# The causal mask of an attention stage, added on VectorE instead of by a matmul

## The chip, the cores and the metric

One core of a Trainium2 chip runs the whole program. The metric is the device time of one execution in microseconds (us). Three runs of the kernel before the change took 4382.16, 4383.40 and 4383.41 us; the median, 4383.4 us, is the number to be predicted for the changed kernel. Kernels are compared by their medians on the same chip.

## The reference

Input x is (4, 1024, 512) in float32. The block computes

```python
xn = layernorm(x)
s = attention(xn, Wq, Wk, Wv, Wo)     # 16 query heads, 4 key/value heads, head size 128, rotary with xpos scale
g = silu(moe(xn, gate_w, w1, w2, w3)) # 8 experts, top 2
return x + s * g
```

What matters here is inside the attention: scores = q k^T / sqrt(128); scores above the diagonal are set to minus infinity; softmax over the keys; times v; times Wo. All is float32. The kernel reaches that precision by splitting each operand into a high and a low part (float32r) and adding three products: high*high, high*low, low*high.

## The kernel before, in words

The program has three stages that follow each other: routing (up to some 0.1 ms), the experts, and the attention, which begins near 2090 us of the span and runs to its end. The change touches only the last.

**Loops of the attention.** A round `it` is one batch entry and one group of four query heads with their key/value head: 4 batches times 4 groups, 16 rounds. In a round there are 8 query tiles i = 0 to 7 of 128 rows. Tile i meets keys 0 to (i+1)*128, so its score rows are 128*(i+1) wide: at most 1024, in two PSUM banks. Each of the four heads h of a tile takes one such row block; heads 0 and 2 use the buffer `p_s[0]`, heads 1 and 3 use `p_s[1]`.

**The software pipeline.** `step(it, i)` is written once for each engine, with the same parts in the same order, and every engine takes its own instructions strictly in that order. Step i holds: the transposes and products with v of tile i-1 (`turn`, `use`), the output projection of tile i-2 (`wo_part`), the q and k/v projections of tile i+1 (`q_part`, `kv`), the scores of heads 2 and 3 of tile i, and, last, the scores of heads 0 and 1 of tile i+1. So "the start of step i" comes right behind the scores of heads 0 and 1 of tile i. `slot_plan` spreads the parts over the slots between two products with v.

**The score path of one head.** TensorE (`scores`, L1291 to L1312) issues three matmuls for every 512 columns (L1308). In the block that holds the diagonal, a fourth matmul (L1311) multiplies an identity by a 128x128 mask of 0 and -1e30 and so adds the mask to the last 128 columns in PSUM. `scored` is then raised. VectorE (`maximum`, L1535) waits for it and reduces the row to its negated maximum; `maxed` releases ScalarE (`exp`, L1428), which computes exp with that bias and its sum. Then VectorE inverts the sum (`invert`, L1542) and GpSimd scales the probabilities (`norm`, L1186).

**What else VectorE does in a step, in its order:** `keep_p` (L1549, the low part of transposed probabilities; TensorE's `use` waits for it), `invert`, in step 2 `split_wo` (four L1578), the rotary products `rope_q` and `rope_k` (L1513, L1517), the maxima of heads 2 and 3, more `keep_p`, in step 6 `split_qkv` (four L1573, the weights of the next round), `keep_qk` (L1559; TensorE's `scores` of head 0 waits for the k part, `a_ktl`), `accumulate` (L1569), `keep_o` (L1564), and last the maxima of heads 0 and 1 of the next tile.

**What else ScalarE and GpSimd do.** ScalarE makes the high parts in the same places: `keep_p` (L1441), `keep_qk` (L1426), `keep_v` (L1419), `split_wo` (L1461), `split_qkv` (L1454). GpSimd adds the two rotary products (`add`, L1193 and L1196; TensorE's `turn_qk`, L1284, waits for that) and splits v (`split_v`, L1206 and L1208).

**Gather steps.** Once for each batch, from step 3 of its fourth round to step 2 of the round behind it, 8 steps in a row also combine the expert output: GpSimd gathers two tiles by an indirect DMA (L1221), VectorE mixes them (L1584, L1586), ScalarE applies silu (L1465, with its own table load), and VectorE gates and adds (`gate`: L1594, L1597, L1598) behind the maxima of heads 0 and 1. There are 4 times 8 such steps; the other 96 are called regular here. The last round also has a tail of steps without scores.

Of the kernel before, what the change touches and what calls it, by code (L numbers as in the profile page):

```python
# [23 lines left out]
ALU = mybir.AluOpType  # L24
# [3 lines left out]
P = 128  # L28
# [934 lines left out]
def stage_attention(nc, x, wq, wk, wv, wo, tables, out, sc, early):  # L963
# [15 lines left out]
    with ExitStack() as ctx:  # L979
        def sb(name, shape, dt=F32):  # L980
            return ctx.enter_context(nc.sbuf_tensor(name, shape, dt))

        def sem(name):
            return ctx.enter_context(nc.semaphore(name))

        def bank(name, n=512):
            return ctx.enter_context(nc.psum_tensor(name, [P, n], F32))

        ident = sb("a_ident", [P, P])
        ident_r = sb("a_ident_r", [P, P], F32R)  # L990
        mask = sb("a_mask", [P, P])
        mask_r = sb("a_mask_r", [P, P], F32R)
# [33 lines left out]
        p_s = [bank(f"a_ps{n}", 1024) for n in range(2)]  # L1026
# [13 lines left out]
        q_roped, k_roped, q_added, k_added = sem("a_q_roped"), sem("a_k_roped"), sem("a_q_added"), sem("a_k_added")  # L1040
        v_hi, v_split = sem("a_v_hi"), sem("a_v_split")
        qk_turned, qk_hi, qk_lo = sem("a_qk_turned"), sem("a_qk_hi"), sem("a_qk_lo")
        scored, maxed, exped = sem("a_scored"), sem("a_maxed"), sem("a_exped")
        inverted, normed = sem("a_inverted"), sem("a_normed")
        p_turned, p_hi, p_lo, p_used = sem("a_p_turned"), sem("a_p_hi"), sem("a_p_lo"), sem("a_p_used")
        o_hi, o_lo = sem("a_o_hi"), sem("a_o_lo")
# [6 lines left out]
        block = ctx.enter_context(nc.Block())  # L1053

        def count(it, i):

            return STEPS * it + i
# [7 lines left out]
        def begun(it, i, n=1):  # L1065

            return not isinstance(it, int) or count(it, i) >= n
# [180 lines left out]
        def _(pe):  # L1248
# [42 lines left out]
            def scores(it, i, h):  # L1291

                t4 = 4 * count(it, i)
                if h == 0:
                    pe.wait_ge(qk_lo, 2 * count(it, i) + 2)
                if i == STEPS // 2 and h == 1:
                    pe.wait_ge(v_kept, count(it, i))
                    pe.wait_ge(k_roped, count(it, i))
                dst = p_s[h % 2]
                if h >= 2 or begun(it, i):  # L1300
                    pe.wait_ge(exped, t4 + h - 1)
                width = (i + 1) * P
                for a in range(0, width, 512):
                    b = min(a + 512, width)
                    diagonal = b == width
                    parts = ((qth, kth), (qth, ktl), (qtl, kth))
                    for n, (q, k) in enumerate(parts):
                        last = nc.tensor.matmul(dst[:, a:b], q[:, h, :], k[:, a:b],  # L1308
                                                start=(n == 0), stop=(n == 2 and not diagonal))
                    if diagonal:  # L1310
                        last = nc.tensor.matmul(dst[:, b - P:b], ident_r[:, :], mask_r[:, :], start=False, stop=True)  # L1311
                last.then_inc(scored, 1)  # L1312

            def turn(it, i, k):
# [41 lines left out]
            def step(it, i, val=True, cur=True, nx=True, wo=True, c=None):  # L1356
# [8 lines left out]
                for k, names in enumerate(plan):  # L1365
                    for d in range(DC):
                        if f"q{d}" in names:
                            q_part(nit, ni, d, m_free)
                    if "kv" in names and KV_ASIDE[ni]:
                        kv(nit, ni)  # L1370
                    if "s2" in names:
                        scores(it, i, 2)
                    if "kv" in names and not KV_ASIDE[ni]:
                        kv(nit, ni)
                    if "s3" in names:
                        scores(it, i, 3)
                    for h in range(2):
                        if f"w{h}" in names:
                            wo_part(wit, wi, h, nx, ni)
                    if k < tiles - 1:  # L1380
                        use(pit, pi, k)
                    if k + 2 < tiles:
                        turn(pit, pi, k + 2)
# [8 lines left out]
                if nx:  # L1392
                    scores(nit, ni, 0)
                    scores(nit, ni, 1)
# [114 lines left out]
        def _(dve):  # L1509
# [24 lines left out]

            def maximum(it, i, h):  # L1535
                dve.wait_ge(scored, 4 * count(it, i) + h + 1)
                nc.vector.tensor_reduce(nmax[i % 2][:, h:h + 1], p_s[h % 2][:, 0:(i + 1) * P], AX_X, ALU.max,  # L1537
                                        negate=True).then_inc(maxed, 1)

# [60 lines left out]
            def step(it, i, val=True, cur=True, nx=True, wo=True, c=None):  # L1600
# [13 lines left out]
                for k, names in enumerate(plan):  # L1614
                    if f"q{DC - 1}" in names:
                        rope_q(nit, ni)
                    if "kv" in names and KV_ASIDE[ni]:
                        rope_k(nit, ni)
                    if "s2" in names:
                        maximum(it, i, 2)  # L1620
                    if "kv" in names and not KV_ASIDE[ni]:
                        rope_k(nit, ni)
                    if "s3" in names:
                        maximum(it, i, 3)
                    if k + 2 < tiles:
                        keep_p(pit, pi, k + 2)
                    for d in range(DC):
                        if split[d] == k and nx_round(it):
                            split_qkv(it + 1, d)
# [10 lines left out]
                if nx:  # L1640
                    maximum(nit, ni, 0)
                    maximum(nit, ni, 1)
# [15 lines left out]
def build(nc, x, wq, wk, wv, wo, gate_w, w1, w2, w3, tables, out):  # L1658
    with ExitStack() as ctx:
        sc = Scratch(nc, ctx)  # L1660
        stage_route(nc, x, gate_w, sc)
        early = Early(nc, ctx)
        stage_experts(nc, w1, w2, w3, wq, wk, wv, tables, sc, early)
        stage_attention(nc, x, wq, wk, wv, wo, tables, out, sc, early)
# [26 lines left out]
```

## Time and profile before

| | |
|---|---|
| median of the runs | 4383.4 us |
| the profiled execution's own time | 4377.99 us |
| its span (first to last instruction) | 4376.2 us |
| granted TensorE clock, mean over the span | 0.984 |
| busy share of the span: PE, DVE, ACT, POOL | 95%, 56%, 43%, 21% |

Engines are PE (TensorE), PEld (its weight loads, which overlap the matmuls), DVE (VectorE), ACT (ScalarE), POOL (GpSimd). A time line gives, for each instruction or run of equal ones, its start and its length in us, the line of the kernel, what it writes and reads, and, in brackets, how long its engine had been idle before it and what ended that. PE's lengths overlap: a matmul's record contains its way through the array, so the spacing of two starts, not the length of a record, is what one costs.

### The profile page before, as it was taken

To read this page: it belongs to the slowest core of one execution; us is meant where nothing else is said; L and a number is where in the kernel's file an instruction comes from. 1 tells how busy PE (TensorE), PEld (TensorE's weight loads), DVE (VectorE), ACT (ScalarE), POOL (GpSimd) and SP (SyncE) were. 2 spreads that over 40 slices of the span, in tenths; PEclk is the share of its full clock that TensorE was granted. 3 is DMA by queue.
4 is the path that set the end of the run, shared out by engine and by line. 5 is a ranking of instruction groups with operands and counts; after the bars stand their busy time and mean duration, and the time that the engine had idled before them with its cause. 6 is when DMAs were issued, how large, how long until landed. Compare 5 with 4: busy or idle time off the path is not lost.

```text
span 4376.2 us, 65137 instructions
## 1 busy us (share of the span) xinstructions
PE 4138.8 (95%) x21938; PEld 3553.4 (81%) x21938; DVE 2434.2 (56%) x4360; ACT 1879.8 (43%) x3872; POOL 938.2 (21%) x1315
## 2 busy tenths in 40 slices
PE   4699999999999999999899998999989999899997
PEld 4588888888889999999788887888878888787885
DVE  7534444343435445544566666666666666766566
ACT  2333333333334444444444455444554444544444
POOL 5200000000000000000333343323333333323333
PEclk9799999999999999999999999999999999999999
DMA  7553333333334444444200022000130001200001
GB/s 261 197 177 115 110 116 114 115 111 105 109 114 158 146 146 146 158 146 146 76 25 10 24 70 86 25 10 24 59 97 11 24 18 62 83 27 25 16 24 63
DMA packets 302630, 388.24 MB, mean 89 GB/s; under 512 B 14096, under 2 KB 205584, under 8 KB 302480
## 3 DMA queue, kind: packets, MB, share of 16 engines
q1 hardware_dynamic: 282080, 331.02, 23.4%
q0 software_dynamic: 11520, 37.76, 2.9%
q10 hardware_dynamic: 8880, 17.56, 1.0%
q8 instruction: 82, 1.34, 0.1%
q14 instruction: 68, 0.56, 0.0%
HBM read 327.76 MB, written 58.53 MB: 88 GB/s over the span
## 4 chain that ended last, share of the span: by engine, by line
PE 41%; DVE 4%; issue 4%; ACT 2%; DMA 1%; POOL 0%; DVEq 0%; ACTq 0%; POOLq 0%; SPq 0%
PE a_ps L1308 9%; PE a_po L1334 8%; PE a_pm L1258 7%; PE a_pm L1351 6%; PE a_ppt L1322 5%; PE a_pm L1273 3%; PE a_ps L1273 1%; PE a_ppt L1284 1%; PE a_ps L1311 1%; DMA a_yg<-expert_out,a_idx 1%; DVE a_nmax L1537 1%; ACT a_wh L1454 1%; DVE a_wl L1573 0%; DVE a_ptl L1549 0%; DVE a_yg L1594 0%
## 5 line engine op out<-in xcount | busy, mean ns | idle before, releaser
L788 PE MATMUL e_up<-e_xth,e_up_hi 128*128 128x512 f32 (+1 forms) x2128 | 764.9, 359 | 4.7 <-DVE e_xtl L879 4.7
L788 PE MATMUL e_up<-e_xtl,e_up_hi 128*128 128x512 f32 (+1 forms) x2128 | 763.6, 359 | 0.0
L788 PE MATMUL e_up<-e_xth,e_up_lo 128*128 128x512 f32 (+1 forms) x2128 | 763.6, 359 | 0.0
L887 DVE TENSOR_TENSOR e_h<-e_up,e_gate 128x512 f32<-128x512 f32 (+1 forms) x266 | 163.8, 616 | 1057.4 <-ACT e_gate L838 1057.4
L838 ACT ACTIVATE e_gate<-e_up 128x512 f32<-128x512 f32 (+1 forms) x266 | 143.1, 538 | 1124.1 <-PE e_up L788 1124.1
L1186 POOL TENSOR_SCALAR a_prob<-a_prob,a_recip 128x896 f32<-128x896 f32 (+7 forms) x512 | 395.8, 785 | 971.4 <-DVE a_recip L1542 970.5
L1549 DVE TENSOR_TENSOR a_ptl<-a_ppt,a_pth 128x512 fp32r<-128x512 f32 x576 | 385.7, 686 | 329.1 <-ACT a_pth L1441 329.1
L1441 ACT ACTIVATE a_pth<-a_ppt 128x512 fp32r<-128x512 f32 x576 | 331.2, 596 | 526.7 <-PE a_ppt L1322 526.7
L1431 ACT ACTIVATE a_prob<-a_ps,a_nmax 128x896 f32<-128x896 f32 (+7 forms) x512 | 379.2, 742 | 293.5 <-DVE a_nmax L1537 293.0
L788 PEld LDWEIGHTS e_up<-e_xth,e_up_hi 128*128 128x128 f32 x2128 | 399.9, 188 | 54.9 <-issue 5.1
L788 PEld LDWEIGHTS e_up<-e_xth,e_up_lo 128*128 128x128 f32 x2128 | 400.0, 188 | 48.9
L788 PEld LDWEIGHTS e_up<-e_xtl,e_up_hi 128*128 128x128 f32 x2128 | 399.9, 188 | 43.8
L1537 DVE TENSOR_REDUCE a_nmax<-a_ps 128x1 f32<-128x896 f32 (+7 forms) x512 | 375.2, 749 | 41.0 <-PE a_ps L1311 34.8
L749 POOL COPY e_idx<-slots 128x4 int32 x20 | 4.0, 201 | 1758.0 <-PE e_up L773 1757.2
L801 PE MATMUL e_py<-e_down_hi,e_hth 128*128 128x512 f32 (+1 forms) x938 | 369.2, 394 | 2.9 <-DVE e_htl L893 2.9
L801 PE MATMUL e_py<-e_down_hi,e_htl 128*128 128x512 f32 (+1 forms) x938 | 366.7, 391 | 0.0
L801 PE MATMUL e_py<-e_down_lo,e_hth 128*128 128x512 f32 (+1 forms) x938 | 365.5, 390 | 0.0
L1322 PE MATMUL a_ppt<-a_ident,a_prob 128*128 128x128 f32 x2304 | 331.4, 275 | 14.9 <-issue 13.2
L872 DVE TENSOR_TENSOR e_up_lo<-e_raw,e_up_hi 128x512 fp32r<-128x512 f32 x540 | 336.5, 684 | 11.1 <-ACT e_up_hi L823 11.0
L1308 PE MATMUL a_ps<-a_kth,a_qth 128*128 128x512 f32 (+3 forms) x768 | 282.1, 367 | 48.7 <-DVE a_ktl L1559 48.5
L1322 PEld LDWEIGHTS a_ppt<-a_ident,a_prob 128*128 128x128 f32 x2304 | 272.4, 141 | 63.4 <-issue 14.2
L823 ACT ACTIVATE e_up_hi<-e_raw 128x512 fp32r<-128x512 f32 x540 | 295.0, 623 | 16.9 <-DMA e_raw<-in_L_ffn_w 16.9
(252 smaller groups left out, 8488.2 us busy)
## 6 DMA issues: line engine op xcount, KB each, us to landing
e_raw<-in_L_ffn_w SPq DMA_DIRECT2D x405, 512.0 KB, 3.8
a_raw<-in_L_attn_Wq SPq DMA_DIRECT2D x16, 1024.0 KB, 5.1
a_raw<-in_L_attn_Wo SPq DMA_DIRECT2D x16, 1024.0 KB, 5.7
expert_out<-e_yo ACTq DMA_DIRECT2D x10, 1024.0 KB, 6.1
r_xin<-in_L_attn_x SPq DMA_DIRECT2D x8, 1024.0 KB, 7.6
xn_rows<-r_xn SPq DMA_DIRECT2D x8, 1024.0 KB, 5.3
xt_hi<-r_xth SPq DMA_DIRECT2D x8, 1024.0 KB, 12.8
xt_lo<-r_xtl SPq DMA_DIRECT2D x8, 1024.0 KB, 13.2
```

What stands on the lines that cost most here:

```text
L788: last = nc.tensor.matmul(p_up[m % 2][k][:, 0:n], ws[:, m % ROOM, k, d, :], xs[:, d, 0:blocks * P].rearrange("p (b t) -> p b t", t=P)[:, : ...
L801: last = nc.tensor.matmul(p_y[b][0:q, :], hs[m % 2][:, b * q:(b + 1) * q], ws[:, m % ROOM, :], start=(m == 0 and i == 0), stop=(m == MT - ...
L872: nc.vector.tensor_tensor(place(up_lo, down_lo, k, m), halves(k, n), place(up_hi, down_hi, k, m).bitcast(F32), ALU.subtract).then_inc(lo_d ...
L1186: nc.gpsimd.tensor_scalar(a, a, recip[i % 2][:, h:h + 1], 1.0, ALU.mult, ALU.mult).then_inc(normed, 1)
L1258: last = nc.tensor.matmul(p_m[:, :], a[:, d, t], w[:, d, 0:GROUP * HD], start=(d == 0 and n == 0), stop=(d == DC - 1 and n == 2))
L1308: last = nc.tensor.matmul(dst[:, a:b], q[:, h, :], k[:, a:b], start=(n == 0), stop=(n == 2 and not diagonal))
L1322: last = nc.tensor.transpose(p_pt[r % 2][:, h * P:(h + 1) * P], prob[i % 2][:, h, k * P:(k + 1) * P], ident[:, :])
L1334: last = nc.tensor.matmul(p_o[:, :], v[:, k, :], p[n % 2][:, :], start=(k == 0 and m == 0), stop=(k == i and m == 2))
L1431: nc.scalar.activation(prob[i % 2][:, h, 0:n], p_s[h % 2][:, 0:n], ACT.Exp, bias=nmax[i % 2][:, h:h + 1], accum_out=total[i % 2][:, h:h + ...
L1441: nc.scalar.activation(pth[n % 2][:, :], p_pt[r % 2][:, :], ACT.Copy).then_inc(p_hi, 1)
L1537: nc.vector.tensor_reduce(nmax[i % 2][:, h:h + 1], p_s[h % 2][:, 0:(i + 1) * P], AX_X, ALU.max, negate=True).then_inc(maxed, 1)
L1549: nc.vector.tensor_tensor(ptl[n % 2][:, :], p_pt[r % 2][:, :], pth[n % 2][:, :].bitcast(F32), ALU.subtract).then_inc(p_lo, 1)
```

## The change

The fourth matmul goes from `scores`. `maximum` gets a `tensor_tensor` add of the 128x128 mask, in place, to the last 128 columns of the score row in PSUM, a new semaphore `masked`, and a wait of VectorE on it ahead of the reduction. All four heads of all tiles are treated so. The float32r copies of the identity and the mask stay as they are, and so does TensorE's wait for them at the start.

```diff
--- before.py
+++ after.py
@@ -1040,7 +1040,7 @@
         q_roped, k_roped, q_added, k_added = sem("a_q_roped"), sem("a_k_roped"), sem("a_q_added"), sem("a_k_added")
         v_hi, v_split = sem("a_v_hi"), sem("a_v_split")
         qk_turned, qk_hi, qk_lo = sem("a_qk_turned"), sem("a_qk_hi"), sem("a_qk_lo")
-        scored, maxed, exped = sem("a_scored"), sem("a_maxed"), sem("a_exped")
+        scored, masked, maxed, exped = sem("a_scored"), sem("a_masked"), sem("a_maxed"), sem("a_exped")
         inverted, normed = sem("a_inverted"), sem("a_normed")
         p_turned, p_hi, p_lo, p_used = sem("a_p_turned"), sem("a_p_hi"), sem("a_p_lo"), sem("a_p_used")
         o_hi, o_lo = sem("a_o_hi"), sem("a_o_lo")
@@ -1302,13 +1302,10 @@
                 width = (i + 1) * P
                 for a in range(0, width, 512):
                     b = min(a + 512, width)
-                    diagonal = b == width
                     parts = ((qth, kth), (qth, ktl), (qtl, kth))
                     for n, (q, k) in enumerate(parts):
                         last = nc.tensor.matmul(dst[:, a:b], q[:, h, :], k[:, a:b],
-                                                start=(n == 0), stop=(n == 2 and not diagonal))
-                    if diagonal:
-                        last = nc.tensor.matmul(dst[:, b - P:b], ident_r[:, :], mask_r[:, :], start=False, stop=True)
+                                                start=(n == 0), stop=(n == 2))
                 last.then_inc(scored, 1)
 
             def turn(it, i, k):
@@ -1534,6 +1531,9 @@
 
             def maximum(it, i, h):
                 dve.wait_ge(scored, 4 * count(it, i) + h + 1)
+                block = p_s[h % 2][:, i * P:(i + 1) * P]
+                nc.vector.tensor_tensor(block, block, mask[:, :], ALU.add).then_inc(masked, 1)
+                dve.wait_ge(masked, 4 * count(it, i) + h + 1)
                 nc.vector.tensor_reduce(nmax[i % 2][:, h:h + 1], p_s[h % 2][:, 0:(i + 1) * P], AX_X, ALU.max,
                                         negate=True).then_inc(maxed, 1)
 
```

## Rows read from the trace of the kernel before

**Rows 1.** The page's head.
```profile
span 4376.2 us, 65137 instructions
```

**Rows 2.** Windows: from:to, then busy us of each engine, clock, DMA share, GB/s.
```profile
2115.00:4356.00 2241.00, 2127.75 (x12062) 1813.74 (x12061) 1452.32 (x2635) 1079.61 (x2321) 775.17 (x1146) 0.99 0.12 38
2936.60:3090.20 153.60, 150.00 (x872) 129.17 (x872) 96.50 (x178) 69.95 (x161) 47.52 (x70) 1.00 0.05 17
...
3130.70:3284.70 154.00, 137.75 (x758) 114.49 (x757) 105.63 (x195) 83.84 (x161) 59.77 (x92) 0.98 0.30 92
```

**Rows 3.** Groups by line and shape, attention: busy us, mean ns, idle before.
```profile
L1311 PE MATMUL a_ps<-a_mask_r,a_ident_r 128*128 128x128 f32 x512 | 121.2, 237 | 0.0
...
L1559 DVE TENSOR_TENSOR a_ktl<-a_ppt,a_kth 128x128 fp32r<-128x128 f32 x128 | 35.8, 280 | 0.3 <-ACT a_kth L1426 0.3
```

**Rows 4.** Waits of PE in the attention: in total, times, longest.
```profile
PE a_ps L1308 <- DVE a_ktl L1559: 48.5, 38, 4.2
PE a_pm L1351 <- DVE a_rs L1517: 27.3, 31, 1.6
```

**Rows 5.** Time line of PE around the mask matmul, tile 5, then tile 4.
```profile
3011.10 0.23 PE L1311 MATMUL a_ps<-a_mask_r,a_ident_r 128*128 128x128 f32 x1
3011.16 0.45 PE L1308 MATMUL a_ps<-a_kth,a_qth 128*128 128x512 f32 x1
...
3001.44 0.27 PE L1311 MATMUL a_ps<-a_mask_r,a_ident_r 128*128 128x128 f32 x1
3001.55 0.33 PE L1273 MATMUL a_pm<-a_wh,a_xth 128*128 128x256 f32 x1
```

**Rows 6.** Time line of DVE: two pairs with a wait on the first's semaphore.
```profile
3141.47 0.48 DVE L1584 TENSOR_SCALAR a_yg<-a_yg,a_wcol 128x512 f32<-128x512 f32 x1
3141.98 0.75 DVE L1586 SCALAR_TENSOR_TENSOR a_yg<-a_yg,a_wcol 128x512 f32<-128x512 f32 x1
...
3149.40 0.68 DVE L1594 TENSOR_TENSOR a_yg<-a_yg,a_acc 128x512 f32<-128x512 f32 x1
3150.19 0.69 DVE L1597 TENSOR_TENSOR a_xo<-a_xo,a_yg 128x512 f32<-128x512 f32 x1
```

**Rows 7.** Time line, regular step 0: DVE, then PE.
```profile
2938.70 1.29 DVE L1549 TENSOR_TENSOR a_ptl<-a_ppt,a_pth 128x512 fp32r<-128x512 f32 x2 [0.82 <-ACT a_pth L1441]
...
2939.72 0.39 PE L1334 MATMUL a_po<-a_pth,a_vh 128*128 128x512 f32 x1
```

**Rows 8.** Time line, regular step 1: POOL, then PE.
```profile
2960.75 1.29 POOL L1193 TENSOR_TENSOR a_qk<-a_rc,a_rs 128x512 f32<-128x512 f32 x1
...
2962.18 0.60 PE L1284 MATMUL a_ppt<-a_ident,a_qk 128*128 128x128 f32 x4
```

**Rows 9.** Time line, regular step 2: ACT, then PE.
```profile
2966.93 0.58 ACT L1431 ACTIVATE a_prob<-a_ps,a_nmax 128x384 f32<-128x384 f32 x1 [1.22 <-DVE a_nmax L1537]
...
2974.08 0.50 PE L1351 MATMUL a_pm<-a_woh,a_oth 128*128 128x512 f32 x1 [1.56 <-DVE a_rs L1517]
```

**Rows 10.** Time line, regular step 6: ACT, then PE.
```profile
3043.86 1.01 ACT L1431 ACTIVATE a_prob<-a_ps,a_nmax 128x896 f32<-128x896 f32 x1 [0.28 <-DVE a_nmax L1537]
...
3049.41 0.49 PE L1308 MATMUL a_ps<-a_kth,a_qth 128*128 128x512 f32 x1 [1.75 <-DVE a_ktl L1559]
```

**Rows 11.** Time line, gather steps 4, 5, 6, 1: ACT, then PE.
```profile
3141.58 0.80 ACT L1431 ACTIVATE a_prob<-a_ps,a_nmax 128x640 f32<-128x640 f32 x1 [0.71 <-DVE a_nmax L1537]
...
3152.02 0.50 PE L1334 MATMUL a_po<-a_pth,a_vh 128*128 128x512 f32 x1 [0.57 <-DVE a_ptl L1549]
...
3190.14 0.68 PE L1308 MATMUL a_ps<-a_kth,a_qth 128*128 128x512 f32 x1 [4.15 <-DVE a_ktl L1559]
...
3245.46 0.66 PE L1284 MATMUL a_ppt<-a_ident,a_qk 128*128 128x128 f32 x4 [2.48 <-POOL a_qk L1193]
```

**Rows 12.** Windows as in rows 2: behind two stalls of PE.
```profile
3190.00:3194.00 4.00, 3.85 (x10) 3.11 (x11) 2.10 (x4) 1.04 (x1) 0.22 (x1) 0.57 0.00 0
3048.00:3051.00 3.00, 1.59 (x8) 1.34 (x8) 2.48 (x6) 0.36 (x1) 2.01 (x2) 1.00 0.31 96
```

## The prediction

> **What bounds the kernel now.** I read the head of the page, then the windows, the groups by line, the waits of PE, and last the time lines of each kind of step. The span is 4376.2 us [rows 1]; the attention is the last 2241 us of it, and there PE is busy 2127.75 us at a clock of 0.99, DVE 1452.32 [rows 2]. A regular round takes 153.6 us, with PE busy 150.0 and DVE 96.5 (63%) [rows 2]. So in most of the attention PE issues without a break, and a matmul less is a gain at once. But it isn't so everywhere. PE waits 48.5 us for the low part of k ahead of the scores of head 0 and 27.3 us for the rotary product ahead of the output projection, in 38 and 31 places [rows 4]: places that come back in every round. There VectorE's work, or what it releases, sets the end, and there the change adds to it. The sum is a balance of these two kinds of places.
>
> **What is removed.** 512 matmuls and as many weight loads. Their records last 237 ns each, 121.2 us in all [rows 3], but that is the way through the array. By starts, the mask matmul takes 0.06 us behind blocks of 256 columns and more (3011.10 to 3011.16) and 0.11 us behind 128-column blocks (3001.44 to 3001.55) [rows 5]. Tiles 0 and 4 end in a 128-column block, so they have the 0.11. A round has 4*(2*0.11 + 6*0.06) = 2.3 us of it, 16 rounds 37 us. That is the most that can be won: 4346.
>
> **What is added.** 512 adds of 128x128 on VectorE and 512 waits of it on itself. No row of before shows a DVE operation that writes PSUM. The nearest is the 128x128 subtraction from PSUM, 0.280 us [rows 3]. For the wait: where DVE waits on its own previous instruction, the second starts 3141.98 - 3141.47 - 0.48 = 0.03 us behind the first's end in one pair and 3150.19 - 3149.40 - 0.68 = 0.11 us in the other, which waits for two things [rows 6]. So an add delays its reduction by 0.28 + 0.03 = 0.31 to 0.28 + 0.11 = 0.39 us. I take 0.34, nearer to the pair with one wait, as this one has one. `scored` comes one mask matmul earlier, which I count with the removed part. On DVE this is 4*8*0.34 = 11 us a round, from 63% to 70%: the engine has room, so only the places count where a reduction lies on the chain to PE.
>
> The Trainium skill ("VectorE: DVE Perf Modes", section "The DRAIN you can't avoid") says that a semaphore after each Vector operation costs nothing beyond the drain that is there anyway. By it the add would cost what it costs without a wait. Rows 6 speak against it by 0.03 to 0.11 us and more, as the first rival works out.
>
> **Regular rounds (12 of them), place by place.** Heads 0 and 1 of a tile are reduced at the start of a step, behind `keep_o`; then exp of head 0 stands ahead of `keep_p` on ScalarE, so one add (that of head 0) moves everything behind it. The add of head 1 runs beside ScalarE's work.
> - Step 0, start: the low part for the first product with v is written from 2938.70 to 2939.99, the first of the two being ready near 2939.39; PE uses it at 2939.72 [rows 7]. The margin is 0.27 us with 0.06 for the hand-over. The add takes 0.34, so PE is 0.07 us later than before, and the four 0.06 to 0.11 us of tile 0's heads 0 and 1 are lost in that wait. +0.07.
> - Step 1: exp of head 0, then the inverse, then GpSimd, which works without a pause up to the q sum, 2960.75 to 2962.04; PE transposes it at 2962.18 [rows 8]. Margin 0.08 with 0.05 for the hand-over. +0.26, and tile 1's masks win nothing.
> - Step 2: DVE's reduction releases exp at 2966.93; from there ScalarE and DVE (keep_p, the four L1578, rope) are one chain to 2974.08, where PE has stood for 1.56 us [rows 9]. +0.34, tile 2's masks win nothing.
> - Step 3: a wait of PE for the k projection's way round, free of the adds, eats the mask of head 3 only.
> - Step 6: the reduction of head 3 stands between two of the L1573. Exp of head 3 waits for it (0.28 us) and the weights' high parts wait behind exp, up to the low part of k and PE's stall of 1.75 us at 3049.41 [rows 10]. +0.34, and tile 6's last mask wins nothing.
> - Everything else is covered by PE's own stream: the starts of steps 4 to 7 have margins of 0.4 us and more at their first product with v, of which add and masks take nearly all; if that cover fails it costs up to 0.1 us each.
> Kept savings: tile 0 heads 2 and 3, 0.22; tile 3 three heads, 0.18; tile 4, 0.44; tile 5, 0.24; tile 6 three heads, 0.18; tile 7, 0.24: together 1.50. Added: 0.07 + 0.26 + 0.34 + 0.34 = 1.01. A regular round wins 0.49, twelve win 5.9 us.
>
> **Gather steps (8 for each batch).** DVE is fuller here, and the gate follows the maxima of heads 0 and 1, ahead of `keep_p`. So PE waits at its first product with v: 0.57 us at 3152.02 in step 5 [rows 11]. For wide tiles head 1's scores come 0.2 us behind head 0's reduction, so of two adds 0.26 to 0.36 us come through; for tile 0 I take 0.45. Tiles 4, 5, 6, 7, 0: 0.32 + 0.36 + 0.32 + 0.26 + 0.45 = 1.7. At the ends of steps 3, 4 and 6 the reduction of head 3 releases exp (ScalarE had waited 0.71 us at 3141.58 [rows 11]), behind it the table load, silu and the parts of q and k: 3*0.34 = 1.0. Step 1: the gate behind two short maxima releases the gather, and PE stands 2.48 us for GpSimd at 3245.46 [rows 11]; both adds come through (0.68), and behind it the adds of heads 2 and 3 before exp and silu (0.6): 1.3. Step 2: both adds ahead of the gate, 0.6. Against this, 0.8 us of masks are kept. Sum +3.8 us; three full sets 11.4, the last one, which runs into the tail, about 1.7. Together 13.
>
> **The rest.** The first steps of round 0, which are all waits, +1. The clock: it fell to 1.2 GHz after the stall of 4.15 us (0.57 in that window) and not after the one of 1.75 us [rows 12]. The stalls of steps 2 and 6 grow to about 2.1 us, that of gather step 1 to over 3. A clock of 0.57 over 4 us is (1 - 0.57)*4/0.5 = 3.4 us at half speed, so a fall costs up to 1.7 us of matmuls. I put in one more, 1.5.
>
> Sum: -5.9 + 13 + 1 + 1.5 = +9.6 us on the profiled execution's 4377.99, that is 4387.6. The median of the runs lies 5.4 us above that execution, so the forecast is 4393. With 0.31 us for the add the roughly 90 places give 3 us less, with 0.39 us 5 us more: 4390 to 4398 for this case.
>
> **Rivals.**
> 1. The wait costs nothing. Two DVE operations of 0.69 us with no wait between them take 1.29 together [rows 7], so the second starts 0.09 ahead of the first's end; a 128-column add without a wait would so cost 0.28 - 0.09 = 0.2 us. Then 0.2 stands for 0.34: 0.5 us less in a regular round, 1.7 in a set of gather steps; -12 + 7 + 1 = -4, so 4379. For it: the drain rule of the page named above. Against it: rows 6. Some other cover of the same size (a margin that I read too small) gives the same time: 4379 to 4388 is taken as this case.
> 2. The clock falls in the regular rounds too. The stalls of steps 2 and 6 pass from 1.75 to 2.1 us, 24 places; if 10 of them bring a fall at up to 1.7 us, it is +15: 4408. For it: the clock does fall after stalls in this stage [rows 12]. Against it: gather step 1 stood 2.48 us [rows 11], and the window of 154 us around it, with the fall of step 6 in it, kept 0.98 [rows 2].
> 3. The stalls swallow the adds. If exp and the parts behind it have slack that I don't see, the twelve rounds win 1.5 us each and the gather steps nothing: -18, so 4365. This is the faster side; against it the chains of rows 9 and 10 have no gap. That all 37 us are won (4346) I hold for excluded by rows 4.
>
> The change does what it says, as far as code goes; that an add which writes PSUM is much slower than one that writes SBUF is part of the range: at 0.45 us it would give 10 us more.
>
> **Numbers.** Forecast case 46%, of which seven tenths lie above the line below; rival 1 (and its kin) 25%; rival 2 or a dearer add 20%; rival 3 7%; 2% elsewhere. What a measurement can tell from no change is about 0.2%, 8.8 us: faster is under 4374.6, slower over 4392.2. Slower 0.32 + 0.20 = 0.52; same 0.14 + 0.25 + 0.01 = 0.40; faster 0.08. The range from 4378 to 4408 leaves out rival 3 and the far ends.
>
> **What would show it.** In the profile after: the add at 0.28 us and the reduction 0.03 to 0.11 us behind it (step "added"); PE's waits for `a_ktl` up by 12*0.34 + 4 or more, those for `a_rs` up by 12*0.5 (steps 2 and 6); a new wait of 0.3 us in every round at the first product with v of step 0 and at the q transposes of step 1; a regular round of 153.1 us in place of 153.6; a set of gather steps longer by 4 us. Fewer than 0.2 us of new waits in steps 1 and 2 would make it wrong on the faster side; a clock below 1 in step 6 of regular rounds, or new waits in steps 4, 5 and 7, on the slower.

## The result and the profile after

The changed kernel takes 4396.5 us (median of 11 runs, 4394.0 to 4400.2), the kernel before 4383.4 (11 runs, 4381.7 to 4391.9). The ratio is 1.0026, 95% interval 1.0017 to 1.0035: 13 us slower. The forecast of 4393 and its range hold the time. That is luck in good part, as the traces show: one term of the sum was 29 us too small, and 14 us went that no step of the working had seen.

The profiled execution took 4396.9 us. The page's head and its engines, to be held against [rows 1]:

```profile
span 4395.1 us, 64625 instructions
PE 4125.9 (94%) x21426; PEld 3512.3 (80%) x21426; DVE 2575.9 (59%) x4872; ACT 1883.1 (43%) x3872; POOL 941.6 (21%) x1315
```

Groups of VectorE by line and shape (busy us, mean ns, idle before), the new one and the widest reduction behind it:

```profile
L1535 DVE TENSOR_TENSOR a_ps<-a_ps,a_mask 128x128 f32<-128x128 f32 x511 | 148.7, 291 | 29.4 <-PE a_ps L1307 27.5
L1537 DVE TENSOR_REDUCE a_nmax<-a_ps 128x1 f32<-128x1024 f32 x64 | 78.4, 1225 | 2.2
```

PE's waits from the attention on (in total, times, longest), as in [rows 4]:

```profile
PE a_ps L1307 <- DVE a_ktl L1559: 57.6, 36, 4.6
PE a_pm L1348 <- DVE a_rs L1514: 39.2, 31, 2.5
PE a_ppt L1284 <- POOL a_qk L1193: 18.3, 17, 3.4
PE a_po L1331 <- DVE a_ptl L1549: 17.0, 19, 1.2
PE a_ppt L1319 <- issue: 5.1, 2, 2.7
```

The add takes 0.291 us, its reduction starts 2.2/64 = 0.034 us behind its end. The waits for the low part of k and for the rotary product, 48.5 and 27.3 us before [rows 4], are 57.6 and 39.2 now; the next two, for GpSimd's sum and for the low part of the probabilities, were 8.5 and 10.6. That is the mechanism of the prediction. The four grow by 37 us together, but PE was also relieved of 512 matmuls; whether more is at work has to be looked for in how fast PE works. Windows of after (columns as in [rows 2]: the clock is third from the end): a regular step 2, then step 7 of a round where the clock fell and of one where it did not:

```profile
2271.28:2287.26 15.98, 13.74 (x68) 11.69 (x67) 11.58 (x25) 7.16 (x18) 6.15 (x8) 0.89 0.31 98
...
2356.81:2379.48 22.67, 22.67 (x114) 18.95 (x115) 15.14 (x26) 9.40 (x18) 7.52 (x8) 0.92 0.14 46
3063.93:3085.09 21.16, 21.16 (x114) 17.71 (x115) 15.14 (x26) 9.39 (x18) 7.52 (x8) 1.00 0.16 50
```

The last two rows have the same 114 matmuls, all back to back, and differ by 1.51 us; the granted clock is 0.92 and 1.00. The same regular step 2 in the kernel before (a window of its trace):

```profile
2270.49:2284.54 14.05, 12.49 (x72) 10.95 (x71) 10.35 (x21) 7.16 (x18) 6.13 (x8) 1.00 0.35 110
```

What happens in such a step, here that of round 6, in the time line of after (start, length, engine, line; in brackets what the engine waited):

```profile
2979.89 0.29 DVE L1535 TENSOR_TENSOR a_ps<-a_ps,a_mask 128x128 f32<-128x128 f32 x1
2980.21 0.56 DVE L1537 TENSOR_REDUCE a_nmax<-a_ps 128x1 f32<-128x384 f32 x1
2980.80 0.58 ACT L1428 ACTIVATE a_prob<-a_ps,a_nmax 128x384 f32<-128x384 f32 x1 [1.56 <-DVE a_nmax L1537]
...
2987.96 0.51 PE L1348 MATMUL a_pm<-a_woh,a_oth 128*128 128x512 f32 x1 [2.25 <-DVE a_rs L1514]
...
2988.55 0.63 PE L1348 MATMUL a_pm<-a_woh,a_otl 128*128 128x512 f32 x1
2988.97 0.63 PE L1348 MATMUL a_pm<-a_woh,a_oth 128*128 128x512 f32 x1
```

ScalarE waits 1.56 us for the reduction, 1.22 before [rows 9]. PE stood 1.56 us at its place in this step [rows 9]; now it stands 2.25 us, and shortly behind it 512-column matmuls start 0.42 us apart (2988.55, 2988.97) instead of 0.23: the clock is at its lower level, 1.2 GHz, for some 3.4 us. Such a fall costs 1.5 to 1.6 us each time.

To add this up I measured every step as the time from the start of the first scores matmul of a tile to that of the next. The medians over the 12 regular rounds, where the clock did not fall (before; change as forecast; change as found; the forecast's terms are put into the steps thus bounded):

| step | before, us | forecast | found |
|---|---|---|---|
| 0 | 18.40 | -0.15 | -0.07 |
| 1 | 10.53 | +0.26 | +0.34 |
| 2 | 14.05 | +0.34 | +0.33, and 1.6 more by the clock in all 12 |
| 3 | 14.55 | -0.18 | -0.29 |
| 4 | 16.63 | -0.44 | -0.50 |
| 5 | 17.79 | -0.24 | -0.27 |
| 6 | 21.57 | +0.16 | +0.08 |
| 7 | 21.54 | -0.24 | -0.38, and 1.5 more by the clock in 7 of 12 |

Step 2's +0.33 without a fall is taken from after_warm below, since all of after's own have one. The attention grew by 19.4 us from the first of these starts to the last: the regular steps without the clock -8.7, the clock in them +30.9, the gather steps with the steps around them +9.9, the start and the last set +1.2, and -13.9 in two single steps: step 3 of rounds 13 and 14. These two took 20.55 and 21.83 us before and 14.25 after. A part of the trace of before that the prediction did not use shows where they come from: PE's waits that end with "issue", and its time line in step 3 of round 13.

```profile
PE a_ppt L1322 <- issue: 13.2, 4, 4.6
```

```profile
3965.26 1.97 PE L1322 MATMUL a_ppt<-a_ident,a_prob 128*128 128x128 f32 x8 [4.27 <-issue]
...
3967.46 0.63 PE L1258 MATMUL a_pm<-a_wl,a_xth 128*128 128x512 f32 x1
3967.89 0.63 PE L1258 MATMUL a_pm<-a_wh,a_xtl 128*128 128x512 f32 x1
```

PE waits 4.27 us for nothing that the profile shows ("issue"), and the clock is at its lower level behind it (0.43 us from start to start). Rounds 12 to 14 are one loop of their own in the code, and step 3 is the first of its body: these are the two jumps back. I take the waits to be for PE's own instructions and call them fetch waits; before_shifted below shows that they can go when nothing but the place of the code changes.

### The profile page after: what moved, and what is told of

It is laid out like the page before. It is cut to its first block, busy times and chain, and to the rows that moved or that the text cites. A ratio compares the mean times of both kernels' runs of the same rounds, so it can differ in the third digit from the quotient of the medians.

```text
span 4395.1 us, 64625 instructions
## 1 busy us (share of the span) xinstructions
PE 4125.9 (94%) x21426; PEld 3512.3 (80%) x21426; DVE 2575.9 (59%) x4872; ACT 1883.1 (43%) x3872; POOL 941.6 (21%) x1315
## 4 chain that ended last, share of the span: by engine, by line
PE 35%; DVE 6%; issue 5%; ACT 4%; POOL 1%; DMA 0%; DVEq 0%; ACTq 0%; POOLq 0%; SPq 0%
PE a_po L1331 8%; PE a_ps L1307 7%; PE a_pm L1348 6%; PE a_pm L1258 5%; PE a_ppt L1319 5%; PE a_pm L1273 3%; DVE a_nmax L1537 1%; PE a_ppt L1284 1%; DVE a_ptl L1549 1%; DVE a_ps L1535 1%; ACT a_prob L1428 1%; ACT a_pth L1438 1%; PE a_ps L1273 1%; ACT a_wh L1451 1%; ACT a_oth L1444 1%
## 5 line engine op out<-in xcount | busy, mean ns | idle before, releaser
L1537 DVE TENSOR_REDUCE a_nmax<-a_ps 128x1 f32<-128x896 f32 (+7 forms) x512 | 388.1, 758 | 17.4
L872 DVE TENSOR_TENSOR e_up_lo<-e_raw,e_up_hi 128x512 fp32r<-128x512 f32 x540 | 336.7, 685 | 10.2 <-ACT e_up_hi L823 10.2
L1307 PE MATMUL a_ps<-a_kth,a_qth 128*128 128x512 f32 (+3 forms) x768 | 279.3, 364 | 58.6 <-DVE a_ktl L1559 57.6
## 6 DMA issues: line engine op xcount, KB each, us to landing
xt_lo<-r_xtl SPq DMA_DIRECT2D x8, 1024.0 KB, 13.1
```

Of the source, the lines that this page charges most:

```text
L872: nc.vector.tensor_tensor(place(up_lo, down_lo, k, m), halves(k, n), place(up_hi, down_hi, k, m).bitcast(F32), ALU.subtract).then_inc(lo_d ...
```

## Experiments

Theory: the change shifts little by itself (regular rounds a little shorter, gather steps longer), and the loss is the clock, which falls behind stalls of PE that the adds on the chain lengthen. Rivals: the adds themselves cost the time; the wait of an add costs nothing; the clock falls because PE has less to do; the 14 us belong to the mask matmuls.

**before_again.** The kernel before once more.

> The kernel before, unchanged, profiled once more. The trace before the change had two waits of TensorE of 4.6 and 4.9 us in step 3 of rounds 13 and 14, put down to 'issue', that the changed kernel doesn't have (step 3 is 6.3 and 7.6 us longer there). If they belong to the kernel as built, they are here again, step 3 of these rounds takes 20 to 22 us, and 10 falls of the clock come between 2115 and 4110 us. If they are chance, step 3 takes 14.5 us in all of rounds 12 to 14, or the waits stand elsewhere.

Measured: 4386.4 us. Step 3 of rounds 13 and 14 took 22.22 and 20.90 us, so the long steps belong to this program and not to one execution. In regular rounds the clock fell twice, behind step 6's stall of 1.76 us, which it did not do in the first trace: the same stall has a fall behind it in one execution and none in the other.

**no_mask.** The mask is left out, on both engines.

```diff
-                    diagonal = b == width
...
-                                                start=(n == 0), stop=(n == 2 and not diagonal))
-                    if diagonal:
-                        last = nc.tensor.matmul(dst[:, b - P:b], ident_r[:, :], mask_r[:, :], start=False, stop=True)
+                                                start=(n == 0), stop=(n == 2))
```

> Neither the mask matmul nor the add: the causal mask is left out, and the rest is as before. My theory (the mask matmul costs 0.06 or 0.11 us by starts, and that is lost where TensorE waits): 20 to 28 us under before, about 4359, with regular steps 2 and 6 as long as before within 0.2 us and no more falls of the clock than before. Rival (every mask matmul is a gain): 37 us under before, 4346.

Measured: 4351.7 us, ratio 0.9932 (0.9915 to 0.9948), 30 us under the kernel before. That lies between my 4359 and the rival's 4346. Step by step the masks on TensorE cost 0.41, 0, 0, 0.29, 0.50, 0.38, 0.33, 0.42 us (steps 0 to 7 without falls): 2.3 us a round, and nothing at all in steps 1 and 2. The fetch waits are gone (14.26 and 14.28 us). And the clock falls, in 4 of 12 regular steps 2 and 8 of 12 steps 7, without a single add, where I had expected no more falls than before: less work for PE ahead of the stall makes the stall longer too.

Tile 5's four masks cost 0.38 us here and tile 7's 0.42, where 0.06 us each would make 0.24. What [rows 5] leave out is the start behind the next one, in the kernel before:

```profile
3011.45 0.40 PE L1308 MATMUL a_ps<-a_ktl,a_qth 128*128 128x512 f32 x1
3011.68 0.39 PE L1308 MATMUL a_ps<-a_kth,a_qtl 128*128 128x512 f32 x1
```

The 512-column matmul that begins 0.06 us behind the mask, at 3011.16, has its follower 0.29 us later, and the next comes 0.23 later, the usual distance. Where a product with v stands behind the mask, 126 times, the median of that distance is 0.284 us, and 0.231 without the mask. So three of the four masks of a wide tile, those ahead of a scores matmul or a product with v, cost 0.06 + 0.05 = 0.11 us. The fourth, ahead of the transposes, costs 0.06. Why the second part arises is not shown.

**add_and_matmul.** TensorE keeps the mask and VectorE adds it as well.

```diff
+                block = p_s[h % 2][:, i * P:(i + 1) * P]
+                nc.vector.tensor_tensor(block, block, mask[:, :], ALU.add).then_inc(masked, 1)
+                dve.wait_ge(masked, 4 * count(it, i) + h + 1)
```

> The add is made and the mask matmul kept (the mask is added twice). My theory: the add's 0.32 us shows in regular steps 1, 2 and 6 (0.25 to 0.35 us each) and in the gather steps (some 15 us in all), 27 us together, and the longer waits let the clock fall in steps 2 and 6 of regular rounds as in the changed kernel, some 20 falls at 1.2 to 1.6 us: 45 to 60 us over before, about 4435. Rival (the falls come only with the masks gone): 4410.

Measured: 4431.9 us (4423.1 to 4437.2), ratio 1.0108 (1.0092 to 1.0125). The adds alone lengthen steps 0, 1, 2 and 6 by 0.17, 0.36, 0.33 and 0.33 us and the other four by 0 to 0.03: the four places of the prediction and no others. The long step 3s are back (21.68 and 21.93 us), and the clock fell 27 times in all, 11 of them behind the stalls of steps 2 and 6 in regular rounds, where I had expected some 20.

**after_warm.** The changed kernel; while PE waits in step 2 and step 6 it does matmuls that nobody reads, 8 of 384 and 6 of 512 columns.

```diff
+                if h == 0 and i == STEPS - 1:
+                    pe.wait_ge(exped, t4 - 1)
+                    for _ in range(WARM_S):
+                        nc.tensor.matmul(p_s[0][:, 0:512], ident_r[:, :], kth[:, 0:512], start=True, stop=True)
...
+                    if nx and i == 0:
+                        for _ in range(WARM_W):
+                            nc.tensor.matmul(p_s[0][:, 512:896], ident_r[:, :], kth[:, 0:384], start=True, stop=True)
```

> The changed kernel with filler matmuls of TensorE (8 of 384 columns in step 2 ahead of its wait for the rotary product, 6 of 512 columns in step 6 ahead of its wait for the low part of k), written to PSUM that nobody reads before it is overwritten. Theory (the clock's falls in regular rounds are the larger part of the loss): the clock stays at 2.4 GHz in regular rounds, step 2 goes from 15.97 to about 14.5 us and step 7 from 22.7 to 21.2 where it was long; 25 to 30 us less than the changed kernel, about 4369, under the kernel before. Rival (the chain through VectorE alone sets it and the clock's cost is hidden behind it): within 3 us of the changed kernel.

Measured: 4365.5 us (4362.5 to 4372.5), ratio 0.9960 (0.9946 to 0.9974), 16 us under the kernel before on the same chip. The changed kernel was 13 us over it, so some 29 us lie between the two. The regular step 2 in its windows:

```profile
2271.01:2285.39 14.38, 13.53 (x77) 11.83 (x76) 11.56 (x25) 7.16 (x18) 6.15 (x8) 1.00 0.32 106
```

The step is 1.6 us shorter with more matmuls in it, at a clock of 1.00; no regular step 2 or 7 has a fall. In the profiled executions the regular steps of after take 30.9 us more than these. So 31 us of the changed kernel's time are the clock, in the regular rounds. This is the number that the prediction put at 1.5.

**before_warm.** The same fillers in the kernel before, as the control.

> The kernel before with the filler matmuls of after_warm (8 of 384 columns in step 2, 6 of 512 in step 6, where TensorE waits). Theory: the fillers are worth only what they save in clock, and the kernel before has no fall of the clock in the stalls of its regular rounds, so regular steps keep their length (10.5, 14.05, 21.5 us for steps 1, 2, 7) and the time stays at 4380 to 4386 us. Rival (the fillers shorten the rounds by some other way, and the 16 us by which after_warm beats the kernel before have nothing to do with the mask): 4350 to 4360 us. The long fetch waits in step 3 of rounds 13 and 14 (21 to 22 us instead of 14.5) stay if the 32 mask matmuls of a round make them; if they hang on where the code happens to lie, they may move or go (-14 us).

Measured: 4365.7 us (4364.2 to 4367.7), ratio 0.9966 (0.9951 to 0.998). My theory said 4380 to 4386 with the fetch waits as they were, and 14 us less if they went; the second came, and the rival's 4350 to 4360 lies lower. The step table says what happened: regular steps are as in the kernel before to within 0.07 us, and step 3 of rounds 13 and 14 takes 14.55 instead of 20.55 and 21.83 us. The fillers did nothing to the clock here; they moved the code, and the fetch waits went, with all 32 mask matmuls still in the loop's body. That also changes what after_warm shows: its lead of 16 us over the kernel before is mostly fetch waits, not the mask. With fillers in both and no fetch waits in either, the change is worth 0.9960 against 0.9966 (two chips, each with the kernel before beside it), which is nothing that the intervals of 6 us each can tell.

**before_shifted.** To see whether it is the code's place alone, 36 matmuls that nobody reads, once, ahead of the attention.

```diff
             pe.wait_ge(mask_split, 1)
+            for _ in range(36):
+                nc.tensor.matmul(p_s[0][:, 0:P], ident_r[:, :], ident_r[:, :], start=True, stop=True)
```

> The kernel before, with 36 matmuls of 128 columns on data that nobody reads, once, ahead of the attention part, where TensorE waits 9.1 us for its first operands. Nothing else changes, but all that follows lies 36 instructions further on in TensorE's stream; the third loop over the rounds (rounds 12 to 14) then begins where it does in before_warm. Theory (the fetch waits in step 3 of rounds 13 and 14 hang on where the loop's code lies): step 3 falls back to 14.55 us in both, the time is 12 to 15 us shorter, 4365 to 4370 us. Rival (they come from how many instructions the loop's body has): 21 to 22 us stay in both rows, 4377 to 4385 us.

Measured: 4373.5 us (4366.2 to 4377.3), ratio 0.9981 (0.9971 to 0.9991). Step 3 took 14.54 us in both rounds: with an unchanged body the waits are gone. The time is not as low as expected, since I had taken the fillers to be hidden. The time line of PE in this kernel:

```profile
2102.63 7.92 PE L1400 MATMUL a_ps<-a_ident_r 128*128 128x128 f32 x36 [6.99 <-ACT a_mask_r L1414]
```

They stand behind the wait for the mask's tile, which comes just when the first operands are there, and at the lower clock take 0.21 us each: the attention starts 6.4 us later. 4380.6 + 6.4 - 13.3 (the two step 3s) = 4373.7, within 0.2 us of the time measured.

**after_shifted.** The changed kernel with 78 of these, so that the third loop starts where it does in the kernel before.

> The changed kernel with 78 such matmuls, as many instructions as the mask matmuls took ahead of the third loop (14 in the steps ahead of the loops, 2 x 32 in the two loop bodies): the loop begins where it does in the kernel before. Theory (the place of the loop's start): the two long step 3s come back, 21 to 22 us instead of 14.25, and the time is some 14 us over the changed kernel: 4405 to 4415 us. Rival (also the loop's length or end decides, it is 32 instructions shorter): step 3 stays at 14.25, or shows something between, 4393 to 4400 us.

Measured: 4414.1 us (4413.4 to 4414.7), ratio 1.0076 (1.0059 to 1.0093). By the sum alone the theory would be confirmed, and it is not: step 3 of rounds 13 and 14 stays at 14.28 and 14.27 us. The profiled execution takes 17.7 us more than that of after: 12.5 of them are the later start of the attention, the other 5 lie in the steps behind it. The place of the loop's start does not decide alone; where its end lies, or its length, must count too. What exactly makes PE wait at these two jumps stays open.

**aside_wait and aside_no_wait.** after_warm with the add's sum written to an SBUF tile that nobody reads, so that the mask is left out of the scores; with and without the wait ahead of the reduction.

```diff
-                nc.vector.tensor_tensor(block, block, mask[:, :], ALU.add).then_inc(masked, 1)
+                nc.vector.tensor_tensor(aside[h % 2][:, :], block, mask[:, :], ALU.add).then_inc(masked, 1)
...
-                dve.wait_ge(masked, 4 * count(it, i) + h + 1)
```

> As after_warm, but the add's sum goes to a tile in SBUF that nobody reads, so that the mask is left out of the scores; the wait on the add stays ahead of the maximum. Only the partner of aside_no_wait: the add takes 0.27 to 0.31 us, steps as in after_warm, 4362 to 4370 us.

> As aside_wait, without the wait between the add and the maximum (nothing depends on it, since the add's result is not read; the mask is left out of the scores). My theory in the prediction: the wait costs the gap from the add's end to the maximum's start, 0.03 us instead of an overlap of 0.08 us, so 0.11 to 0.12 us per head on the chain: regular steps 1, 2 and 6 shorter by 0.12 each, in all 5 to 8 us under aside_wait. Rival (the wait on one's own add costs nothing, the engine would drain in any case): the maximum starts 0.03 us behind the add's end here too, and the time is that of aside_wait within 2 us.

Measured: 4365.1 us (4364.5 to 4367.1) with the wait, 4351.7 (4347.7 to 4352.6) without. Groups by line of the first and then of the second (busy us, mean ns, idle before):

```profile
L1544 DVE TENSOR_TENSOR a_aside<-a_ps,a_mask 128x128 f32<-128x128 f32 x503 | 141.7, 282 | 15.4 <-PE a_ps L1313 13.5
L1546 DVE TENSOR_REDUCE a_nmax<-a_ps 128x1 f32<-128x1024 f32 x64 | 78.4, 1225 | 2.2
```

```profile
L1544 DVE TENSOR_TENSOR a_aside<-a_ps,a_mask 128x128 f32<-128x128 f32 x502 | 141.7, 282 | 18.1 <-PE a_ps L1313 16.1
L1545 DVE TENSOR_REDUCE a_nmax<-a_ps 128x1 f32<-128x1024 f32 x64 | 77.7, 1214 | 0.0
```

With the wait the reduction starts 0.034 us behind the add's end; without it, 0.082 us ahead of that end (mean over 512), and it lasts 0.011 us less. Steps 0, 1, 2 and 6 get shorter by 0.13, 0.16, 0.13 and 0.12 us, as a wait worth 0.116 + 0.011 = 0.127 us makes them. In all 13.4 us, of which 8.4 in regular steps: more than the 5 to 8 expected, because step 5 (0.11), the first steps of round 0 (2.2 in all) and the gather steps have the add on the chain as well. The rival, that a wait on one's own result costs nothing, falls. The changed kernel itself without the wait was not tried, since its reduction would race with the add.

**mixed_warm.** Each mask where the table says that it is free.

```diff
+    ON_PE = [(0, 0), (6, 3)] + [(i, h) for i in (1, 2) for h in range(4)]
+    ADDED = [(i, h) for i in range(8) for h in range(4) if (i, h) not in ON_PE]
...
-                    diagonal = b == width
+                    diagonal = b == width and (i, h) in ON_PE
...
+                if (i, h) in ADDED:
+                    block = p_s[h % 2][:, i * P:(i + 1) * P]
+                    nc.vector.tensor_tensor(block, block, mask[:, :], ALU.add).then_inc(masked, 1)
+                    dve.wait_ge(masked, len(ADDED) * it + ADDED.index((i, h)) + 1)
```

> As after_warm, but each mask stands where the step table says that it is cheapest: TensorE keeps it for head 0 of tile 0, all heads of tiles 1 and 2 and head 3 of tile 6 (10 of 32); VectorE adds the other 22. Theory (an add costs 0.33 us where VectorE is on the chain and nothing where TensorE is behind, a mask matmul the reverse): regular steps 1 and 2 fall back by 0.3 us each, step 6 and step 0 by 0.3 each, the others stay, so 1.2 x 12 = 14 us under after_warm with a little from the four rounds with gather steps: 4346 to 4356 us. Rival (an add costs little anywhere, the places make no difference): 4362 to 4368 us. If the ten mask matmuls bring back the fetch waits of rounds 13 and 14, 4360 to 4370 us, and the step table shows 21 us in two rows of step 3.

Measured: 4351.2 us (4349.5 to 4354.3), ratio 0.9933 (0.9917 to 0.9950). Against the kernel before the regular steps 0 to 7 change by -0.33, 0, 0, -0.29, -0.50, -0.27, -0.34 and -0.36 us: the cost of the masks on TensorE (no_mask above) is saved where they were moved, and no chain grows. Rounds 13 and 14 keep a part of the fetch waits (18.23 and 19.11 us).

**mixed_warm_shifted.** The same with 49 matmuls ahead of the attention.

> mixed_warm with 49 such matmuls, so that its third loop begins where it does in before_warm, which shows no fetch waits. Theory (place of the loop): step 3 of rounds 13 and 14 takes 14.25 us instead of 18.2 and 19.1, 8 to 9 us under mixed_warm: 4340 to 4345 us. Rival: the waits stay, 4348 to 4354 us.

Measured: 4355.2 us (4353.9 to 4356.2), ratio 0.9943 (0.9926 to 0.9959). The two steps come down to 15.91 and 16.02 us, not to 14.25, and the fillers cost 7.6 us of start. Neither reading is borne out in full.

**mixed.** The same split of the masks without any filler.

> mixed_warm without its fillers: TensorE keeps the mask of head 0 of tile 0, of tiles 1 and 2 and of head 3 of tile 6, VectorE adds the other 22. Theory (the falls of the clock follow stalls that the adds on the chain made longer, 2.25 us instead of 1.8 us in step 2): with no add on these two chains the stalls are as short as before, regular steps 2 and 7 keep 14.05 and 21.2 us, at most a few fall by chance, and the time is that of mixed_warm within 5 us where the fetch waits in step 3 are the same: 4346 to 4360 us. Rival (TensorE falls because it has less to do, as with no mask at all, where 5 of 12 steps 2 and 8 of 12 steps 7 fell): 10 or more falls in regular rounds at 1.6 us each, 4365 to 4375 us.

Measured: 4350.3 us (4348.1 to 4354.6), ratio 0.9935 (0.9918 to 0.9951). It beats both kernels, the one before by 29 us on the same chip and with it the changed one, which was 13 us slower, by some 42. It is as fast as the kernel without any mask (ratio 0.9932), which loses some 19 us to its 12 falls. The window of a regular step 2:

```profile
2270.24:2284.28 14.04, 12.48 (x72) 10.96 (x71) 10.37 (x21) 7.16 (x18) 6.14 (x8) 1.00 0.35 109
```

The time line of PE at the stall in it:

```profile
2279.47 0.50 PE L1353 MATMUL a_pm<-a_woh,a_oth 128*128 128x512 f32 x1 [1.56 <-DVE a_rs L1519]
2279.80 0.39 PE L1353 MATMUL a_pm<-a_wol,a_oth 128*128 128x512 f32 x1
2280.03 0.40 PE L1353 MATMUL a_pm<-a_woh,a_otl 128*128 128x512 f32 x1
```

The stall is 1.56 us as before, and the matmuls behind it start 0.23 us apart. No regular step 2 or 7 has a fall. Some 23 of the 29 us are the masks saved in regular steps, 10.5 the shorter step 3s (15.98 and 15.90 us), the gather steps give 4 back. The rival (TensorE falls because it has less to do) is wrong for this kernel: where 22 mask matmuls were taken away but the stalls kept their length, nothing fell.

The kernels together, the stalls of PE in steps 2 and 6 of regular rounds and how often the clock fell behind them (12 places each):

| stall | where | falls |
|---|---|---|
| 1.56 us | step 2 of before, before_again, before_shifted, mixed | 0, 0, 0, 0 |
| 1.90 | step 2 of no_mask, add_and_matmul | 4, 6 |
| 2.24 | step 2 of after, after_shifted | 12, 12 |
| 1.75 | step 6 of before, before_again, before_shifted, mixed | 0, 2, 0, 0 |
| 1.87 | step 6 of no_mask | 8 |
| 2.10 | step 6 of add_and_matmul | 5 |
| 2.21 | step 6 of after, after_shifted | 7, 7 |
| 0.7 to 0.9 | both, with fillers (after_warm) | 0 |

Step 2 goes in order of the stall; step 6 does not quite, so the stall's length is not the only thing that counts, and what else does is open.

## Why the prediction was right or wrong

- **Removed, nothing where PE waits: right; 0.06 us a mask elsewhere: too small.** Steps 1 and 2 indeed win nothing by the removal. But behind a wide block a mask costs 0.11 us in three of four places, and [rows 5] were read for 0.06 in all. With the adds in place, taking the masks away is worth 1.97 us a regular round (steps of after against add_and_matmul, without falls), where the sum had 1.50. The 2.3 us a round of no_mask equal the 2.3 of the working by chance: the working counts 32 masks, and the steps with tiles 1 and 2 gave nothing. For the same reason 37 us was not "the most that can be won".
- **Added, 0.34 us a head on the chain: right.** 0.291 + 0.034 = 0.325. The adds alone cost 1.22 us a round in add_and_matmul, where the sum had 1.01, most of the difference in steps 0 and 1. An add that writes PSUM takes 0.011 us more than the subtraction that was its nearest row, and 0.009 more than the same add into SBUF; both bounds of 0.31 and 0.39 held it.
- **The wait of the add: right, it is not free.** The runs aside_wait and aside_no_wait put the wait at 0.127 us. The Trainium skill ("VectorE: DVE Perf Modes", section "The DRAIN you can't avoid") says that a semaphore after each Vector operation costs nothing extra; the measurement decides against it for this operation, which waits on the one ahead of it.
- **Regular rounds -0.49: right in sign and place, a little small.** -0.76 without the clock, which is the 1.22 of the adds less the 1.97 of the masks, but for rounding. Every one of the eight steps moved in the direction forecast. Of the new waits of 0.3 us that it named, that of step 1 is there with 0.54 us, that of step 0 with 0.11 only. One number of that part was misread: 153.6 us is a window of nine steps. A round by its starts takes 135.0 us. No term rests on it, but "153.1 in place of 153.6" could not have been seen as stated.
- **Gather steps +13: right in kind, the sum in part by luck.** +9.9 in the three full sets with the steps behind them, where the sum had 11.4, and +0.6 in the last set, where it had 1.7. The stalls grew where it said and by more: 0.57 to 1.05 us at the first product with v of tile 5, 4.15 to 4.60 at the low part of k, 2.48 to 3.42 at the q transposes. But the lower clock stands for 23.9 us of the three sets in place of 13.7. Half of these 10.2 us, some 4 to 5, is my estimate of what that costs, and it was in no term of this part.
- **The clock, "one more fall", 1.5 us: wrong.** This is the step that failed: 19 falls in regular rounds, 31 us. The prediction said that the stalls of steps 2 and 6 would both grow to about 2.1 us. But step 2's was 1.56 us and grew by 0.68: by 0.35 because the chain got longer (add_and_matmul: 1.91), and by 0.34 because PE, relieved of the masks ahead of it, came there earlier (no_mask: 1.90). In step 6 the same two are 0.35 and 0.12 (2.10 and 1.87), together 2.21. A stall grows at both ends, and I counted one. And then I took 4.15 us with a fall and 1.75 without one as if nothing lay between them, and put the new stalls on the safe side. Rival 2 had the mechanism right, with 10 falls where there were 19. Its counter-argument was misread: 0.98 over 154 us [rows 2] is (1 - 0.98) * 154 / 0.5 = some 6 us at half speed, room for two falls of 3.4 us and not for the one of step 6. The second stands in the trace of before, behind a stall of 2.06 us:

```profile
3267.96 0.65 PE L1322 MATMUL a_ppt<-a_ident,a_prob 128*128 128x128 f32 x4 [2.06 <-issue]
...
3262.00:3272.50 10.50, 7.47 (x30) 5.73 (x29) 6.59 (x12) 5.60 (x11) 1.44 (x3) 0.84 0.28 90
```

A clock of 0.84 over these 10.5 us is again 3.4 us at half speed. So the trace had a fall behind a stall as long as those that were forecast.
- **Not seen: the fetch waits, -14 us.** The row stood in the trace of before, 13.2 us of "issue" waits of PE in 4 places, 4.3 and 4.6 us of it at the two jumps. I had read only the two largest groups of waits [rows 4]. That they would go could not have been known, but that 14 us stood there, tied to no work, could.

Without the fetch waits in both the change costs 4396.5 - (4383.4 - 13.3) = 26 us, 0.6%. The forecast was near because an error of 29 us and one of 14 us had opposite signs; the regular and the gather steps came out some 3 us each under their terms. In the profiled executions the difference is 18.9 us where the sum had 9.6; between the medians it is 13.1, as the profiled execution of before lay 5.4 us under its median.

## What to carry to other kernels

Before moving work off a busy engine, list per place which engine is late there; a piece is free on the engine that waits, and here ten of the 32 masks of a round belonged on TensorE and 22 on VectorE. Work moved from TensorE to the engine that it waits for lengthens the stall twice, and a longer stall can cost more in the clock behind it than in itself: put the stalls of the trace in order of length, mark those with a fall behind them, and price every new stall by its neighbours in that list. And read the small rows of waits, "issue" too, before comparing two programs: a change of code alone moved this one by 14 us.

## What the runs showed of the hardware

- The same stall has a fall of the granted clock behind it in some rounds and not in others: none of 48 places at 1.56 us, 2 of 48 at 1.75, 23 of 48 between 1.87 and 2.10 (4, 6, 8 and 5), 38 of 48 from 2.20 to 2.25. The stall of 2.48 us at 3245.46 of before [rows 11] has none. A fall costs 1.5 to 1.6 us where matmuls follow without a break.
- Matmuls that nobody reads, put where PE waits, kept the clock up and cost nothing: after_warm's step 2 is as long as that of add_and_matmul without a fall (14.38 us both).
- At the jump back of one of three loops with the same body in source, PE waited 4.3 and 4.6 us for nothing that the profile shows, and each time the clock fell too: 6.0 and 7.3 us a jump. 36 instructions more ahead of the loop made both go; 78 more in another kernel did not bring them back.
- A reduction on VectorE that waits on the add directly ahead of it starts 0.034 us behind its end; without the wait it starts 0.082 us ahead of it.
- A 128-column mask matmul costs 0.11 us of the stream of scores matmuls and products with v: 0.06 us up to the next start and 0.05 at the start behind that. Ahead of transposes it costs 0.06.
